# A cross attention's softmax on turned scores: keys on partitions, a running maximum over key tiles, four heads at a time

### What is the reference?

```python
q = _rms_norm((draft_hidden @ Wq.T).reshape(bsz, draft_len, H, HD), q_norm_w)
k = _rms_norm((kv_in @ Wk.T).reshape(bsz, total_len, KVH, HD), k_norm_w)
v = (kv_in @ Wv.T).reshape(bsz, total_len, KVH, HD).transpose(0, 2, 1, 3)
q = _rope(q, draft_position_ids)
k = _rope(k, full_position_ids)
k = jnp.repeat(k, N_REP, axis=1)
v = jnp.repeat(v, N_REP, axis=1)
scores = jnp.einsum('bhqd,bhkd->bhqk', q, k) * SCALE
probs = jax.nn.softmax(scores, axis=-1)
attn = jnp.einsum('bhqk,bhkd->bhqd', probs, v)
return attn @ Wo.T
```

### Which lines change?

The scores are computed turned: one matmul per key tile of 128 keys, with that tile as weights and the queries of all four heads (512 columns) as moving data, so keys lie on the partitions from the start and no exponential is transposed. ScalarE copies each tile's scores to SBUF; VectorE keeps an elementwise maximum over the 17 tiles (`top`), which at the unit's end is transposed, reduced over its rows, spread over all partitions by four more matmuls and copied (`shift`). VectorE subtracts it from each of the 17 tiles, ScalarE takes the exponential in place, and the values matmuls use the result as weights, against values that have got a 129th column of ones, which gives the sum. A unit's values are interleaved with the scores of the next unit and the projections of the one after that. The output is projected and added to the state once per unit. The query weights are kept for two units and loaded again from memory for the others.

```diff
@@ -1573,8 +1573,11 @@
                 sp.dma_start(wb, A["L2_ffn_lora_B_T"]).then_inc(k.w_loaded[8], 16)
                 sp.dma_start(biasf, A["L2_ffn_b"].rearrange("(a n) -> a n", a=1).to_broadcast([P, D])).then_inc(k.w_loaded[8], 16)
                 sp.dma_start(gb, A["L2_ffn_gate_b"].rearrange("(a n) -> a n", a=1).to_broadcast([P, LORAS])).then_inc(k.w_loaded[8], 16)
-                for t, n in ((k.wv3, "Wv"), (k.wk3, "Wk"), (k.wq3, "Wq")):
+                for t, n in ((k.wv3, "Wv"), (k.wk3, "Wk")):
                     sp.dma_start(t[:], A["L3_xattn_" + n + "_T"].rearrange("(c p) n -> p c n", p=P)).then_inc(k.w_loaded[9], 16)
+                share = H3 * HD3 // KVH
+                for i in range(2):
+                    sp.dma_start(k.wq3[:, i], A["L3_xattn_Wq_T"].rearrange("(c p) n -> p c n", p=P)[:, :, i * share:(i + 1) * share]).then_inc(k.w_loaded[9], 16)
                 for sem in old:
                     sp.sem_clear(sem)
 
...
             return spent[:, a * HD3:a * HD3 + n].rearrange("p (" + " ".join(names) + " n) -> p " + " ".join(names) + " n", **dict(zip(names, dims)))
         t1, t2, sq = from_spent(0, 4, 4), from_spent(16, 2, 4), from_spent(24, 2, 4)
-        qt, et, ot = from_spent(32, 2, NQ), from_spent(40, 2, 4), from_spent(48, H3)
+        qt, ot = from_spent(32, 2, NQ), from_spent(40, NQ)
+        top, shift = from_spent(44, NQ), from_spent(48, NQ)
+        LATE = 3
+        late = from_spent(52, LATE, NQ)
+        early = sb("weights_T", [P, KT3 - LATE, W])
         st = sb("rms", [P, 4, 3, 4])
...
+        NW = 4 * 16
         FIRST = (1, 2, 3, 0, 4, 5)
+        PROJECT_AT = (0, 2, 4, 6, 8, 10)
+        TURN_AT = (5, 7, 9, 11, 13, 15)
+        PROJECT_AT_0 = (0, 3, 6, 9, 12, 15)
+        TURN_AT_0 = (9, 12, 15)
+        AHEAD_SHIFT, AHEAD_EXP = 3, 2
...
                 for sem in old:
                     sp.sem_clear(sem)
+                for u in range(2, NU):
+                    kv = u % KVH
+                    sp.wait_ge(s.proj_in_psum, at(u - 2, 0) + 1)
+                    sp.dma_start(wq[:, u % 2], A["L3_xattn_Wq_T"].rearrange("(c p) n -> p c n", p=P)[:, :, kv * W:(kv + 1) * W]).then_inc(wq_loaded[u % 2], 16)
 
             @block.tensor
             def _(pe):
...
+                def scores(u, j):
+                    key = ("s", u, j)
+                    if j == 0:
+                        pe.wait_ge(s.taken, number["k", u, 0] + 1)
+                    if j % 4 == 0:
+                        pe.wait_ge(s.taken, number["k", u, j // 4 + 1] + 1)
+                    free_ring(key)
+                    nc.tensor.matmul(k.bank(s_bank(key)), kt[:, u % 2, j * P:(j + 1) * P], flat(qt[:, u % 2]), start=True, stop=True).then_inc(s.scores_in_psum, 1)
+
+                def turn_max(u):
+                    pe.wait_ge(s.maxed, KT3 * (u + 1))
+                    if u >= 2:
+                        pe.wait_ge(s.out_taken, u - 1)
+                    for h in range(NQ):
+                        last = nc.tensor.transpose(k.bank(M_BANK, P, P, h * P), top[:, h], k.ident[:])
+                    last.then_inc(s.max_turned, 1)
+
+                def spread_max(u):
+                    pe.wait_ge(s.max_ready, u + 1)
+                    for h in range(NQ):
+                        last = nc.tensor.matmul(k.bank(M_BANK, P, P, h * P), mrow[:, u % 2, h:h + 1].to_broadcast([P, P]), k.ident[:], start=True, stop=True)
+                    last.then_inc(s.max_spread, 1)
+
+                def values(u, j):
+                    if j == 0:
+                        pe.wait_ge(s.v_taken, values_before(u + 1))
+                        if u:
+                            pe.wait_ge(s.on_ready, u)
+                        else:
+                            pe.wait_ge(s.filled, 3)
+                        for bank in O_BANKS:
+                            nc.tensor.matmul(k.bank(bank, P, 2 * (HD3 + 1)), zero[:, 0:P], zero[:], start=True, stop=False)
+                    pe.wait_ge(s.exp_done, KT3 * u + j + 1)
+                    for h in range(NQ):
+                        last = nc.tensor.matmul(k.bank(O_BANKS[h // 2], P, HD3 + 1, (h % 2) * (HD3 + 1)), wt(j)[:, h * P:(h + 1) * P], vt[:, u % 2, j],
+                                                start=False, stop=(j == KT3 - 1 and h % 2 == 1))
+                    last.then_inc(s.weighed, 1)
+
+                def turn_out(u):
+                    key = ("o", u)
+                    pe.wait_ge(s.on_ready, u + 1)
+                    turn_free(key)
+                    for h in range(NQ):
+                        last = nc.tensor.transpose(k.bank(turn_bank(key), P, P, h * P), on[:, h], k.ident[:])
+                    last.then_inc(s.turn_in_psum, 1)
+
+                def project_out(u):
+                    kv = u % KVH
+                    if u == 0:
+                        pe.wait_ge(k.wo_loaded, 16)
+                    pe.wait_ge(s.taken, number["o", u] + 1)
+                    if u + 1 < NU:
+                        pe.wait_ge(s.shift_ready, u + 2)
+                    matmul_acc(nc, k.bank(M_BANK, P, D), [(ot[:, h], wo[:, kv * NQ + h]) for h in range(NQ)]).then_inc(s.out_ready, 1)
+
+                def between(u):
+
+                    v = list(value_groups(u))
                     if u >= EARLY:
...
+                        project_values(u, v.pop(0))
+                    turn_max(u)
+                    project_values(u, v.pop(0))
+                    if u == 0:
+                        for i in range(len(TURN_AT_0), NGR - 1):
+                            turn_group(1, i)
+                    spread_max(u)
+                    if u:
+                        turn_out(u - 1)
+                    else:
+                        turn_group(1, NGR - 1)
+                    if v:
+                        project_values(u, v.pop(0))
+                        project_values(u, v.pop(0))
+                    if u:
+                        project_out(u - 1)
+                    if v:
+                        project_values(u, v.pop(0))
...
+                turn_group(0, FIRST[3])
+                for j in range(KT3):
+                    if j == 8:
+                        turn_group(0, FIRST[4])
+                    if j == 9:
+                        turn_group(0, FIRST[5])
+                    scores(0, j)
+                    if j in PROJECT_AT_0:
+                        project(1, PROJECT_AT_0.index(j))
+                    if j in TURN_AT_0:
+                        turn_group(1, TURN_AT_0.index(j))
+                for u in range(NU):
+                    between(u)
+                    for j in range(KT3):
+                        values(u, j)
+                        if u + 1 < NU:
+                            scores(u + 1, j)
+                        if u + 2 < NU and j in PROJECT_AT:
+                            project(u + 2, PROJECT_AT.index(j))
+                        if u + 2 < NU and j in TURN_AT:
+                            turn_group(u + 2, TURN_AT.index(j))
+                turn_out(NU - 1)
+                project_out(NU - 1)
...
+                nc.gpsimd.memset(vt[:, :, :, HD3:HD3 + 1].rearrange("p a t n -> p a (t n)"), 1.0).then_inc(s.filled, 1)
...
+                def copy_scores(u, j):
+                    act.wait_ge(s.scores_in_psum, KT3 * u + j + 1)
+                    if u:
+                        act.wait_ge(s.weighed, KT3 * (u - 1) + j + 1)
+                    nc.scalar.copy(wt(j), k.bank(s_bank(("s", u, j)))).then_inc(s.copied, 1)
+
+                def take_shift(u):
+                    act.wait_ge(s.max_spread, u + 1)
+                    if u:
+                        act.wait_ge(s.shifted, KT3 * u)
+                    nc.scalar.copy(flat(shift), k.bank(M_BANK)).then_inc(s.shift_ready, 1)
+
+                def exps(u, j):
+                    act.wait_ge(s.shifted, KT3 * u + j + 1)
+                    nc.scalar.activation(wt(j), wt(j), ACT.Exp, scale=SCALE).then_inc(s.exp_done, 1)
+
+                def take_out(u):
+                    key = ("o", u)
                     act.wait_ge(s.turn_in_psum, number[key] + 1)
-                    if n >= H3:
-                        act.wait_ge(s.out_ready, 1)
-                    nc.scalar.copy(ot[:, n % H3], k.bank(turn_bank(key), P, P)).then_inc(s.taken_act, 1)
-
-                def take_exps(n, g):
-                    key, q = ("e", n, g), n * NG + g
-                    act.wait_ge(s.turn_in_psum, number[key] + 1)
-                    if q >= 2:
-                        act.wait_ge(s.et_used, q - 1)
-                    nc.scalar.copy(et[:, q % 2].rearrange("p a n -> p (a n)"), k.bank(turn_bank(key))).then_inc(s.taken_act, 1)
+                    if u:
+                        act.wait_ge(s.out_ready, u)
+                    nc.scalar.copy(flat(ot), k.bank(turn_bank(key))).then_inc(s.taken, 1)
+
+                def between(u):
+                    v = list(value_groups(u))
+                    if u >= EARLY:
+                        take_values(u, v.pop(0))
```

(166 more changed lines are left out.)

322 lines of the change are left out of this document (61 added, 261 removed).

### What does the profiler show before the change?

The page is one execution under the profiler, slowest core; times in us unless marked ns, Lnnn a source line. Parts: engine busy times, 40 slices in busy tenths (PEclk is TensorE's granted clock), DMA queues, the critical chain, the costliest instruction groups (busy, mean ns, idle before and its releaser), DMA issues. The chain is left out here.

```text
span 1649.2 us, 25002 instructions
## 1 busy us (share of the span) xinstructions
PE 1459.9 (89%) x8552; PEld 1040.0 (63%) x8552; DVE 1061.0 (64%) x2194; ACT 843.3 (51%) x2244; POOL 424.9 (26%) x513
## 2 busy tenths in 40 slices
PE   7877988858997889987799999999999889999969
PEld 5653444436755477776577777787787436666657
DVE  4687989735675566655355655345443579999953
ACT  2447989821123373354334444243343478999931
POOL 2243000000000003412224224224220017777710
PEclk9976999968998899988899999999999999999979
DMA  3003999946421414001000000000000343333120
GB/s 140 1 1 75 179 182 185 183 131 184 127 80 32 96 36 139 1 1 52 1 1 1 1 1 1 1 1 1 1 1 1 122 141 115 116 116 116 40 71 13
DMA packets 190489, 110.85 MB, mean 67 GB/s; under 512 B 150121, under 2 KB 166505, under 8 KB 189468
## 3 DMA queue, kind: packets, MB, share of 16 engines
q1 hardware_dynamic: 190364, 109.26, 25.4%
HBM read 75.41 MB, written 0.26 MB: 46 GB/s over the span
## 5 line engine op out<-in xcount | busy, mean ns | idle before, releaser
L672 DVE TENSOR_REDUCE x_row_max<-banks 128x1 f32<-128x512 f32 x248 | 152.4, 680 | 15.4 <-PE banks L366 15.3
L575 ACT ACTIVATE x_v_full<-banks,x_neg_max,x_q_scale 128x1024 int16<-128x1024 f32 x128 | 153.3, 1201 | 15.8 <-DMA x_v_full<-x_v_full 8.9
L2390 PE MATMUL banks<-x_v,ctx_tokens 128*128 128x128 f32 x1088 | 148.7, 277 | 11.2 <-ACT ctx_tokens L2555 6.2
L212 PE MATMUL banks<-a_w_ring,x_normed_T 128*128 128x512 f32 x320 | 146.6, 598 | 4.8 <-DVE a_r L3162 4.8
L2390 PEld LDWEIGHTS banks<-x_v,ctx_tokens 128*128 128x128 f32 x1088 | 134.0, 192 | 16.0 <-ACT ctx_tokens L2555 7.7
L2638 DVE TENSOR_REDUCE x_small<-banks 128x1 f32<-128x2048 f32 x32 | 73.3, 2291 | 86.8 <-PE banks L2371 86.8
L2371 PE MATMUL banks<-x_kT,ctx_tokens 128*128 128x512 f32 x256 | 118.8, 608 | 4.3 <-ACT x_exps L2537 4.3
L2479 POOL TENSOR_TENSOR ctx_tokens<-ctx_tokens 128x512 f32<-128x512 f32 (+1 forms) x48 | 54.4, 1133 | 232.0 <-DVE ctx_tokens L2620 232.0
L366 PE MATMUL banks<-x_kT_parts,x_qT_int 64*128 64x512 bf16 x512 | 103.5, 408 | 6.5 <-DVE x_row_max L672 3.1
L427 PEld LDWEIGHTS banks<-x_v_full,x_v_int 128*16 128x16 f16 x1024 | 57.7, 91 | 77.8 <-DMA x_v_full<-x_v_full 45.9
L212 PEld LDWEIGHTS banks<-a_w_ring,x_normed_T 128*128 128x128 f32 x320 | 59.1, 192 | 68.8 <-issue 68.8
(11 more groups left out here) (526 smaller groups left out, 3300.2 us busy)
## 6 DMA issues: line engine op xcount, KB each, us to landing
a_w_ring<-in_L_attn_WB_T SPq DMA_DIRECT2D x16, 512.0 KB
a_w_ring<-in_L_attn_WC_T SPq DMA_DIRECT2D x16, 512.0 KB
f_w_gate_up<-in_L_ffn_gate_up SPq DMA_DIRECT2D x18, 352.0 KB
ctx_tokens<-in_ctx SPq DMA_DIRECT2D x16, 256.0 KB, 5.7
a_w_ring<-in_L_attn_Wth_T SPq DMA_DIRECT2D x8, 512.0 KB
a_bias_ring<-in_L_attn_B_bias_perm SPq DMA_DIRECT2D x16, 256.0 KB
a_bias_ring<-in_L_attn_C_bias_perm SPq DMA_DIRECT2D x16, 256.0 KB
f_w_down<-in_L_ffn_down SPq DMA_DIRECT2D x18, 176.0 KB
```

Of the source, the lines that this page charges most:

```text
L212: last = nc.tensor.matmul(out, lhsT, rhs, start=(i == 0), stop=(i == len(pairs) - 1))
L575: nc.scalar.activation(eb[:, q % RING], k.ps[:, 2 + 2 * (q % 2):4 + 2 * (q % 2), :].rearrange("p a n -> p (a n)"), ACT.Exp, bias=nb[:, v % ...
L672: nc.vector.reduce_max(mx[:, u % 2, i:i + 1], k.bank(MBANK[m % 3]), AX.X).then_inc(s.max_taken, 1)
L2390: last = nc.tensor.matmul(k.bank(7, P, HD3), et[:, (n * NG + g) % 2, j % 4], vt[:, u % 2, j], start=(j == 0), stop=(j == KT3 - 1))
```

### What were the times without the change?

| what | value |
|---|---|
| time, median of three runs | 1651.22 us |
| span of the profiled execution | 1649.2 us |
| TensorE matmul busy over the span | 1459.9 us (89%) |
| VectorE busy | 1061.0 us (64%) |
| ScalarE busy | 843.3 us (51%) |
| GpSimd busy | 424.9 us (26%) |
| the stage's heads | from 790.7 us (first scores) to 1283.23 us (last addition to the state) |
| ScalarE's copy of 128x512 out of a bank in this stage | 0.585 us each, 64 of them |
| ScalarE's exponential of 128x2048 | 1.975 us each, 32 of them |
| VectorE's row maximum of 128x2048 | 2.291 us each, 32 of them |

### Did it help?

The edit saved 3.0% of the run time.

The changed kernel takes 1603.05 us, the median of four runs (1602.85 to 1604.83), against 1651.91 us beside it: a ratio of 0.970 (95% interval 0.968 to 0.972), or 48.9 us less.

A forecast was written before the change was run, and what follows sets the result against it. TensorE was taken to bound the stage, busy 448 of 475 us. Its net -49 us, +10 for position tables, +12 for the chain between units and -10 for short stalls gave about -37 us: 1614 us, range 1597 to 1640.

The forecast's parts named there:

- The main term: TensorE's queue: 544 transposes leave, 60 us, less 11 us added for the maximum; net -49 us, counting nearly in full.
- 60 us for 544 transposes at 0.11 us each: TensorE's queue: the removed transposes cost 0.11 us each from start to start, 60 us in all.
- 11 us for turning and spreading the maximum: TensorE, per unit: four added transposes (0.44 us) and four spreading matmuls (about 0.9 us), 11 us over eight units.
- 10 us less of short waits in the units: TensorE's short stalls, about 20 us before: part of them goes, entered in the sum as -10 us.
- VectorE's passes at 0.63 us: VectorE: 272 added passes over 512 columns of SBUF, estimated at 0.63 us each, 171 us.
- the forecast's way to a slower result: VectorE's in-place SBUF passes beside GpSimd's take twice the estimate, ending near 1675 us; slower by over 0.5%: chance 0.06.
- 22 us for the position tables on VectorE and for the chain from maximum to exponential between the units: First two units: tables share VectorE with the passes, 10 us; between units: chain of about 7 us, some 12 us over the kernel.

The follow-up runs named there:

- a form of the changed kernel whose later units have no waits for exponentials: Changed kernel with the running maximum read from the scores' bank instead of the SBUF copy: 1591.55 us; with 476 idle transposes added, 1638.56 us.
- the faster kernel of 1584.58 us: Changed kernel with the maximum read from the bank, angle steps spread and unit 1's last projection one tile earlier: 1584.58 us, ratio 0.959.

### Why was the prediction right?

The forecast was 1614 us, 37 us less than before; it measured 1603.05 us, 48.9 us less, inside the range. The main term was right. Two of the smaller ones were not, and the range was wide enough for them.

**The main cause.** TensorE's queue bounds this stage, and 544 transposes of the exponentials left it. Leaving those transposes and their copies out of the kernel before took 71.8 us off. Putting 476 transposes (52 us) into a form of the changed kernel whose later units have no waits for exponentials cost 47.0 us and lengthened each later unit by 7.45 us, the full price of its 68. Estimated from the pace of its records, the work in the queue became 47 us shorter, and the stage 47.6 us: waits and pauses came to some 60 us both before and after.

**60 us for 544 transposes at 0.11 us each: right.** Those 7.45 us for 68 are 0.110 us each.

**11 us for turning and spreading the maximum: right.** With the maximum left out altogether a later unit took 52.09 us, against 53.43 us with only the subtraction left out: 1.34 us per unit.

**10 us less of short waits in the units: too small.** A later unit took 63.8 us with its share of the output projection, which the kernel before makes once in four units, and takes 54.63 us. Of these 9.2 us the queue gives 5.9 us: 7.4 us of transposes, less 1.3 us for the maximum and 0.2 us for the zeroing of the output banks, which the forecast had left out. The other 3.3 us are waits and pauses; from the third unit on they make some 19 us. Leaving the transposes and their copies out of the kernel before made a unit 8.9 us shorter (54.9 us), 1.5 us more than the transposes' time, so 1.5 us of the waits hang on them. What ended the rest no run shows.

**VectorE's passes at 0.63 us: mis-sized.** A pass alone takes 0.68 us. 216 of the 264 passes of maximum and subtraction averaged 0.84 us (0.829 and 0.849), the others 0.70. Beside a GpSimd instruction over 512 columns one took 1.3 us or more, which is what the forecast's way to a slower result had named, but only 49 of the 264 did. Reading the scores for the maximum from their bank in place of the copy in SBUF, which freed half of the passes from it, gave back 11.5 us. (That way to a slower result was also set against 59 us of TensorE per unit before, the mean of a stretch with the shorter first units in it; a later unit took 63.8 us.) The forecast held all the same because VectorE is busy only 38 of each 54 us in the later units.

**22 us for the position tables on VectorE and for the chain from maximum to exponential between the units: near, but composed otherwise.** The start of the stage gave back some 18 us against the kernel before. The waits were as named: 4.3, 3.3 and 2.2 us for the last maximum pass of the first three units, while VectorE also made the tables. Spreading the tables' passes over more of the first unit took off another 7.0 us, with the maximum already read from the bank. Two things were left out of the sum. The granted clock stands at 0.50 behind such a wait; filling the waits with idle transposes took off 3.9 us. And the kernel before had a costly start of its own, which the forecast did not credit: a wait of 4.3 us for its first exponential and a granted clock of 0.52 from 800 to 806 us behind it. How the 18 us divide between these was not measured.

So the 11 us between forecast and result are 9 us of later waits that went and 4 us less at the start, against 2 us more in the queue. That the start came near is in part luck, since two costs were missing on opposite sides.

The gain is smaller than the transposes' worth because the exact maximum now runs across partitions: leaving it out gave another 43.9 us (1559.17 us), 36 of them before the fourth unit's values. That this is because the first two units have hardly any value projections to cover the chain is read from the program, and no run changed it.

### What carries over to other kernels?

When a matmul queue is full, the layout that needs no transposes is worth their time in the queue, 0.11 us each here, and the copies' waits with them. Before moving work to VectorE beside a busy GpSimd, look at where its operands lie: one input in a bank in place of SBUF kept 128 passes short, for 11.5 us. Test for room in a queue by putting dead work into it: of 7.4 us a later unit took 1.2 us without getting longer, that was wait, and naming its cause led to the faster kernel of 1584.58 us. And when the pace of a loop is compared between two kernels, count the work that one of them does only now and then: here the output projection, once in four units, hid 1.8 us of the gain per unit.

### What did the runs show of the hardware?

A float32 VectorE pass over 128x512 with both inputs in SBUF lasts 0.68 us alone and mostly 1.3 to 1.4 us (once 1.64 us) when it meets a GpSimd instruction over 512 columns; beside one over 4 columns it stayed at 0.68 us. With one input in a bank all 128 passes took 0.67 to 0.69 us. The Trainium skill says so in "SBUF — State Buffer", section "Who interferes with whom": a VectorE instruction with two SBUF inputs contends with a GpSimd instruction that reads SBUF, and one with at most one SBUF input, outside the modes that use two ports, doesn't. The trace agrees with both halves, the first for instructions over 512 columns.

GpSimd's instructions lengthen too. Its addition over 128x512 took 1.27 us before and 1.61 us after, and one over 4 columns 0.19 and 0.52 us. With the subtraction left out the addition was back at 1.30 us, and with the maximum left out as well the small one at 0.20 us. Reading the maximum from the bank left both long (1.61 and 0.47 us).

Adding useless matmuls made a kernel faster. With the wait of 4.3 us that ends at 825.4 us the granted clock fell to 0.50, the 1.2 GHz level, and the four transposes behind it took 1.12 us in place of 0.60 in later units; 92 identity transposes in three such waits took off 3.9 us. The intervals of the two runs' ratios just meet, but the trace has the later units begin 4.2 us earlier too.
